# A recommendation tower on one core: all engines' queues reordered to one chunk of lag, loops unrolled

## The chip, the cores and the metric

The kernel runs on one core of a Trainium2 chip. The metric is device time in microseconds (us): the median of several runs. A profile is of one execution, with a span of its own.

## The reference

For each of 512 examples, 26 rows of 64 numbers are gathered from 26 tables, projected to 128, normalized, mixed into 32 tokens and normalized again; a 33rd token comes from a dense part. The products of all pairs of tokens, with a linear layer and a normalization, give the features of a perceptron. Cut to what matters:

```python
x = layer_norm(dense_t @ Wd.T, gd, bd)
y = layer_norm(jnp.einsum('bnd,ed->bne', sparse_t, Ws), gs, bs)
y = layer_norm(jnp.einsum('bne,pn->bep', y, Wsi), gsi, bsi)
T = jnp.concatenate([x[:, None, :], jnp.swapaxes(y, 1, 2)], axis=1)
Z = jnp.einsum('bnd,bmd->bnm', T, T)
z = layer_norm(Z[:, TRIL_I, TRIL_J] @ Wl.T, gl, bl) * mask     # 384 of 512 kept
h = jnp.concatenate([z, r_dense_t], axis=1)
h = jnp.maximum(h @ W_top1 + b_top1, 0.0)
h = jnp.maximum(h @ W_top2 + b_top2, 0.0)
y = h @ W_top3
```

All is float32.

## The kernel before

The batch is cut into four tiles t of 128 examples, and a tile into two halves of 64. The rows of a tile fill 13 groups of 128 rows in each half, so POOL issues 26 indirect gathers a tile (L288). The groups of both halves are worked on in pairs, and a tile in four chunks m = 0 to 3: chunk 0 has four pairs of groups, the others three. `rows` holds one tile; before it gathers chunk (t,m), POOL waits for `mix_done` of chunk (t-1,m+1), or of (t-1,3) for m = 3 (L284).

A chunk goes through these functions:

- TensorE `transpose_rows` (L356) into `p_rt`; ScalarE `rows_out` (L553) moves it out; TensorE `quad_rows` (L364) into `p_q`.
- VectorE `scale_rows`: product and sum (L838, L841); ScalarE `row_root` (L564); VectorE's reciprocal (L843) and scaling of the rows (L845).
- TensorE `mix_tables` (L372) into `p_mix`; ScalarE `mix_move` (L558), two halves; TensorE `widen` (L382) into `p_y`, two halves; ScalarE `square` (L585), two halves.
- VectorE `token_variance` (L851), ScalarE `token_root` (L590), VectorE `make_tokens` (L857, L862).
- TensorE `token_products` (L393), ScalarE `gram_move` (L570) into `grams`.

Of `p_rt`, `p_q`, `p_mix`, `p_y` and `p_g` there is one each. When a tile's four chunks are in `grams`, its top follows: VectorE `features` and `pair_features` (L871, L877, L883), TensorE `turn_features` (L405 to L409), ScalarE `features_out`, TensorE `interact` in four blocks (L420, L422), ScalarE `interactions_out` (L635, L637), VectorE `sum_squares` (L887), TensorE `feature_variance` (L430), ScalarE `feature_root`, VectorE `invert_deviation` (L892), TensorE `top1` in four blocks (L437), VectorE `first_layer` (L900, L903), ScalarE `relu1`, TensorE `top2` (L447), `relu2`, `top3` (L456), `outputs`.

Weights are prepared in between, in tiles 0 and 1: `dense_share` and `dense_move` four times, `top_bias` (L341), `turn_bias` (L348), `extra_weights` (L331, L333), and on ScalarE `scale_top`, `add_bias`, `scale_pairs` (L607) and `centre_extra`; on VectorE `pair_sums` and `extra_sums`.

The order is written by hand: each engine runs its own `step(t, m)` for all chunks and does its part in that order; semaphores hold it back until what it needs is there. In TensorE's step, transposes and quad are of chunk (t,m), mixing and widening of the chunk before, the token products of the third before; the top of a tile lies up to two tiles behind its chunks. Tiles 0 and 1 are written out, tiles 2 and 3 are a loop (`Fori`), and a tail written by hand follows.

## Time and profile before

| | us |
|---|---|
| median of 3 runs | 178.45 |
| lowest, highest | 178.10, 180.64 |
| profiled execution, span | 177.5 |
| TensorE busy in it | 153.7 |
| VectorE busy | 118.7 |
| POOL busy | 101.1 |
| ScalarE busy | 89.9 |

The span runs from the first to the last instruction. An engine is busy while one of its instructions runs; a matmul of TensorE is pipelined, so the next can start before one's row ends. PE is TensorE, DVE is VectorE, ACT is ScalarE. "Issue" is time in which an engine waited for nothing that the profile shows. A float32 `matmul` of the program shows as two passes.

### The profile page before, as it was taken

What the parts mean: (1) busy time and instruction counts of PE and PEld (TensorE: products, weight loads), DVE (VectorE), ACT (ScalarE), POOL (GpSimd) and SP (SyncE); (2) the same over time, 40 slices, a digit from 0 to 9 for tenths busy, and PEclk for the clock granted to TensorE, in tenths of its full rate; (3) what the DMA queues carried; (4) which work ended last, traced back from release to release, by engine and by line L of the source; (5) the groups of instructions that cost most, each with busy time, mean ns of one, the idle gap of its engine ahead of it and who ended that gap; (6) DMA issues with size and microseconds to landing.
All of it is one profiled execution on the core that took longest, in us unless ns stands there. A gap on an engine that the chain in (4) does not pass through costs nothing.

```text
span 177.5 us, 4366 instructions
## 1 busy us (share of the span) xinstructions
PE 153.7 (87%) x1798; PEld 114.6 (65%) x1798; DVE 118.7 (67%) x224; ACT 89.9 (51%) x201; POOL 101.1 (57%) x109
## 2 busy tenths in 40 slices
PE   2499796889699958875999999999999997989984
PEld 2244360758183655745979787696978764879972
DVE  2289896456858768933248889865888986675250
ACT  3014254555554758592256467655556766333242
POOL 3777777777777777777777777777774000000000
PEclk9999999686999969995699999999999999999999
DMA  5994601011111111111111110111111000000000
GB/s 107 382 350 140 213 17 30 22 33 22 30 28 30 29 29 29 26 25 26 33 23 33 22 33 22 33 25 29 29 23 22 0 0 4 0 4 0 0 4 0
DMA packets 5265, 8.46 MB, mean 48 GB/s; under 512 B 1889, under 2 KB 2273, under 8 KB 5122
## 3 DMA queue, kind: packets, MB, share of 16 engines
q0 software_dynamic: 3328, 3.41, 9.1%
q1 hardware_dynamic: 1922, 4.83, 7.9%
q8 instruction: 11, 0.18, 0.4%
q14 instruction: 4, 0.03, 0.1%
HBM read 8.23 MB, written 0.00 MB: 46 GB/s over the span
## 4 chain that ended last, share of the span: by engine, by line
POOL 33%; PE 28%; DVE 16%; issue 14%; ACT 5%; DMA 2%; DVEq 0%; ACTq 0%
POOL rows L288 33%; PE p_a L420 5%; PE p_y L382 3%; PE p_b L447 3%; PE p_mix L372 3%; DVE y_var L851 3%; PE p_q L364 2%; DVE tok L862 2%; DVE q_var L841 2%; PE p_mix L420 2%; DVE prod L838 2%; DVE z_sum L887 2%; PE p_g L393 2%; PE p_a L437 2%; DMA rows<-in_table,idx 1%
## 5 line engine op out<-in xcount | busy, mean ns | idle before, releaser
L288 POOL DMA_INDIRECT rows<-in_table,idx x104 | 100.5, 966 | 31.7 <-issue 31.4
L382 PE MATMUL p_y<-mix,ws_g 65*128 65x512 f32 x64 | 31.9, 622 | 0.9 <-DVE tok L862 0.9
L372 PE MATMUL p_mix<-proj,rows 128*128 128x192 f32 (+4 forms) x128 | 23.8, 336 | 0.0
L851 DVE TENSOR_REDUCE y_var<-sq 128x16 f32<-128x512 f32 x32 | 20.4, 675 | 3.8 <-ACT sq L585 3.8
L558 ACT ACTIVATE mix<-p_mix 64x512 f32<-64x512 f32 x32 | 18.8, 588 | 7.1 <-PE p_mix L372 6.6
L372 PEld LDWEIGHTS p_mix<-proj,rows 128*128 128x128 f32 x128 | 22.2, 217 | 0.1
L862 DVE TENSOR_TENSOR tok<-p_y,y_inv 128x512 f32<-128x512 f32 x32 | 20.6, 685 | 1.1
L356 PEld LDWEIGHTS p_rt<-setup_a_sb,rows 128*128 128x128 f32 x52 | 6.5, 151 | 21.1 <-issue 11.0
L356 PE MATMUL p_rt<-setup_a_sb,rows 128*128 128x128 f32 x52 | 9.5, 299 | 12.0 <-DMA rows<-in_table,idx 12.0
L585 ACT ACTIVATE sq<-p_y 128x512 f32<-128x512 f32 x32 | 17.8, 589 | 1.9 <-PE p_y L382 1.9
L382 PEld LDWEIGHTS p_y<-mix,ws_g 65*128 65x128 f32 x64 | 11.2, 196 | 10.2 <-issue 7.9
L553 ACT ACTIVATE rows_t<-p_rt 128x384 f32<-128x384 f32 (+1 forms) x16 | 8.2, 514 | 15.1 <-PE p_rt L356 15.0
L364 PE MATMUL p_q<-quad,rows_t 128*128 128x128 f32 x104 | 15.8, 294 | 0.0
L838 DVE TENSOR_TENSOR prod<-p_q,rows 128x384 f32<-128x384 f32 (+1 forms) x16 | 9.3, 578 | 9.4 <-PE p_q L364 9.1
L364 PEld LDWEIGHTS p_q<-quad,rows_t 128*128 128x128 f32 x104 | 14.4, 210 | 0.5 <-issue 0.5
L857 DVE RECIPROCAL y_inv<-y_std 128x32 f32<-128x32 f32 x16 | 5.6, 352 | 13.2 <-ACT y_std L590 13.2
L420 PEld LDWEIGHTS p_a<-zt,wp 128*128 128x128 f32 x96 | 13.0, 207 | 1.8 <-issue 1.7
L420 PE MATMUL p_a<-zt,wp 128*128 128x128 f32 x96 | 14.0, 292 | 0.0
L393 PE MATMUL p_g<-tok 128*32 128x34 f32 x1024 | 13.5, 199 | 0.4 <-DVE tok L862 0.3
L393 PEld LDWEIGHTS p_g<-tok 128*32 128x32 f32 x1024 | 11.1, 109 | 3.5 <-issue 1.2
L564 ACT ACTIVATE q_std<-q_var,first_sb 128x6 f32<-128x6 f32 (+1 forms) x16 | 4.8, 299 | 16.4 <-DVE q_var L841 16.4
L570 ACT ACTIVATE grams<-p_g 128x272 f32<-128x272 f32 x16 | 10.2, 636 | 2.8 <-PE p_g L393 2.6
(142 smaller groups left out, 212.8 us busy)
## 6 DMA issues: line engine op xcount, KB each, us to landing
rows<-in_table,idx POOLq DMA_INDIRECT x104, 2.4
w<-in_w_top SPq DMA_DIRECT2D x5, 256.0 KB, 3.4
wp<-in_w_pairs SPq DMA_DIRECT2D x1, 1024.0 KB, 9.1
dn<-in_dense SPq DMA_DIRECT2D x1, 512.0 KB, 4.9
w_d<-in_w_top_dense SPq DMA_DIRECT2D x1, 512.0 KB, 6.8
setup_a_sb<-in_setup_a SPq DMA_DIRECT2D x1, 503.0 KB, 5.8
setup_b_sb<-in_setup_b SPq DMA_DIRECT2D x1, 479.0 KB, 7.6
first_sb<-in_first SPq DMA_DIRECT2D x1, 144.5 KB, 2.2
```

Of the source, the lines that this page charges most:

```text
L288: pool.indirect_dma_start(out=rows[:, g, half, :], out_offset=None, in_=table, in_offset=bass.IndirectOffsetOnAxis(ap=idx[:, t, c:c + 1], ...
L356: mm = pe.transpose(p_rt[:, i * P:(i + 1) * P], rows[:, g, :, :].rearrange("p h d -> p (h d)"), ident)
L364: mm = pe.matmul(p_q[:, i * P:(i + 1) * P], rows_t[:, i, :], quad[:, :], start=True, stop=True)
L372: mm = pe.matmul(p_mix[:, lo:hi], rows[:, g, :, :].rearrange("p h d -> p (h d)"), proj[:, g, j0:j1, :], start=(i == 0), stop=(i == len(NEE ...
L382: pe.matmul(p_y[:, half * COLS:(half + 1) * COLS], ws_g[:, :], mix[:, half, :, :].rearrange("p b q -> p (b q)"), start=True, stop=True)\
L393: mm = pe.matmul(p_g[32 * j:32 * j + 32, s * GRAM:(s + 1) * GRAM], tok[:, m % 2, b, 2:GRAM], tok[:, m % 2, b, :], start=True, stop=True)
L420: pe.matmul(to[:, o * P:(o + 1) * P], wp[:, c, o * P:(o + 1) * P], zt[:, c, :], start=(c == 0), stop=False)
L558: act.activation(mix[0:D_SP, half, :, :].rearrange("p b q -> p (b q)"), p_mix[half * D_SP:(half + 1) * D_SP, :], ACT.Copy).then_inc(mix_ou ...
L585: act.activation(sq[:, half * COLS:(half + 1) * COLS], p_y[:, half * COLS:(half + 1) * COLS], ACT.Square, scale=float(PROJ) ** -0.5).then_ ...
L838: dve.tensor_tensor(prod[:, 0:k, :, :], p_q[:, 0:k * P].rearrange("p (g h d) -> p g h d", h=2, d=D_SP), here, ALU.mult).then_inc(prod_done, 1)
L851: dve.tensor_reduce(y_var[:, half * EX:(half + 1) * EX], sq[:, half * COLS:(half + 1) * COLS].rearrange("p (b q) -> p b q", q=PROJ), AX.X, ...
L862: dve.tensor_tensor(tok[:, m % 2, b, 2:GRAM], p_y[:, half * COLS:(half + 1) * COLS].rearrange("p (b q) -> p b q", q=PROJ), y_inv[:, b].uns ...
```

## The change

All three compute engines get a new order. A step now takes one chunk from its transposes to its squares: TensorE's transposes, quad, mixing and widening are all of (t,m), and the token products are of the chunk before. The top of tile t-1 is cut into pieces within the four steps of tile t: features in m = 0; turning and two blocks of `interact` in m = 1; the other two, one before and one behind quad, in m = 2; variance and `top1` in m = 3; `top2` and `top3` in m = 0 of the tile behind. VectorE's `scale_rows` is split, with the tokens' reciprocal between its parts. The preparation of the weights is placed anew between steps of tiles 0 and 1. The loops over tiles 2 and 3 are unrolled, and the tail is shorter. No instruction is added to or taken from the computation. The core of the diff; left out are the lines on `real`, `places` and indices:

```diff
@@ -219,12 +219,11 @@
 
 
 
-        def back(t, m, k):
-            return (t, m - k) if k <= m else (t - 1, m - k + CHUNKS)
+        def before(t, m):
...
                 mm.then_inc(out_done, 1)
 
             def step(t, m):
-                before, third = back(t, m, 1), back(t, m, 3)
-                if real(t):
-                    transpose_rows(t, m)
-                if m == 0 and isinstance(t, int) and t == 0:
+                u = t - 1
+                transpose_rows(t, m)
+                if t == 0 and m == 0:
                     dense_share(2)
-                if real(*before):
-                    mix_tables(*before)
-                if m == 1 and real(t - 2):
-                    feature_variance(t - 2)
-                if m == 0 and real(t - 2):
-                    interact(t - 2, [1, 2, 3])
-                if m == 2 and real(t - 2):
-                    top2(t - 2)
-                if real(t):
-                    quad_rows(t, m)
-                if real(*third):
-                    token_products(*third)
-                if m == 3 and real(t - 1):
-                    turn_features(t - 1)
-                if m == 1 and real(t - 2):
-                    top1(t - 2)
-                if m == 2 and real(t - 2):
-                    top3(t - 2)
-                if real(*before):
-                    widen(*before)
-                if m == 3 and real(t - 1):
-                    interact(t - 1, [0])
+                if m == 1 and real(u):
+                    turn_features(u)
+                if m == 2 and real(u):
+                    interact(u, [2])
+                if m == 3 and real(u):
+                    feature_variance(u)
+                quad_rows(t, m)
+                if m == 0 and real(u - 1):
+                    top2(u - 1)
+                if m == 1 and real(u):
+                    interact(u, [0, 1])
+                if m == 2 and real(u):
+                    interact(u, [3])
+                if m == 3 and real(u):
+                    top1(u, [0, 1, 2])
+                mix_tables(t, m)
+                if m == 3 and real(u):
+                    top1(u, [3])
+                if real(*before(t, m)):
+                    token_products(*before(t, m))
+                if m == 0 and real(u - 1):
+                    top3(u - 1)
+                widen(t, m)
 
             dense_share(0)
             pe.wait_ge(a_in, 16)
@@ -493,46 +492,34 @@
             dense_share(1)
             step(0, 0)
             dense_share(3)
-            pe.wait_ge(dense_out, 2)
-            step(0, 1)
             top_bias()
             pe.wait_ge(proj_ready, 2)
+            step(0, 1)
+            turn_bias()
             step(0, 2)
-            turn_bias()
+            extra_weights([0, 1])
             step(0, 3)
-            extra_weights([0, 1])
+            extra_weights([2, 3])
             step(1, 0)
-            extra_weights([2, 3])
+            pe.wait_ge(x_ready, TILES)
             step(1, 1)
             step(1, 2)
-            pe.wait_ge(x_ready, TILES)
-            step(1, 3)
             pe.wait_ge(top_ready, 3)
             pe.wait_ge(w2_in, 32)
-            with pe.Fori(2, TILES) as t:
+            step(1, 3)
+            for t in range(2, TILES):
                 for m in range(CHUNKS):
                     step(t, m)
 
-
             t, u = TILES - 1, TILES - 2
-            mix_tables(t, 3)
-            token_products(t, 1)
-            widen(t, 3)
-            token_products(t, 2)
-            interact(u, [1, 2])
             token_products(t, 3)
-            interact(u, [3])
-            top1(u, [0, 1])
+            top2(u)
             turn_features(t)
-            feature_variance(u)
-            top1(u, [2, 3])
+            top3(u)
             interact(t)
-            top2(u, [0])
             top1(t, [0, 1])
             feature_variance(t)
             top1(t, [2, 3])
-            top2(u, [1])
-            top3(u)
             top2(t)
             top3(t)
...
-            def step(t, m, early=None, between=None):
-
-                before, second, third = (back(t, m, k) for k in (1, 2, 3))
-                if real(t):
-                    rows_out(t, m)
-                if m == 0 and isinstance(t, int) and t == 0:
+                act.activation(y_sb[:, t * P:(t + 1) * P], to[0:1, 0:P], ACT.Copy).then_inc(out_put, 1)
+
+            def step(t, m, between=None):
+
+                u = t - 1
+                rows_out(t, m)
+                if t == 0 and m == 0:
                     dense_move(2)
-                if m == 1 and real(t - 2):
-                    feature_root(t - 2)
-                if real(*second):
-                    token_root(*second)
-                if real(*before):
-                    mix_move(*before)
-                if m == 0 and real(t - 2):
-                    interactions_out(t - 2)
-                if m == 2 and real(t - 2):
-                    relu2(t - 2)
-                if m == 3 and real(t - 1):
-                    features_out(t - 1)
-                if early:
-                    early()
-                if real(t):
-                    row_root(t, m)
-                if real(*third):
-                    gram_move(*third)
-                if m == 2 and real(t - 2):
-                    outputs(t - 2)
+                if m == 1 and real(u):
+                    features_out(u)
+                if m == 3 and real(u):
+                    feature_root(u)
+                if real(*before(t, m)):
+                    token_root(*before(t, m))
+                put_dense_token(t, m)
+                row_root(t, m)
+                if m == 2 and real(u):
+                    interactions_out(u)
+                if m == 0 and real(u - 1):
+                    relu2(u - 1)
+                mix_move(t, m)
+                if real(*before(t, m)):
+                    gram_move(*before(t, m))
+                if m == 0 and real(u - 1):
+                    outputs(u - 1)
+                square(t, m)
+                if m == 3 and real(u):
+                    relu1(u)
                 if between:
                     between()
-                if real(*before):
-                    put_dense_token(*before)
-                    square(*before)
-                if m == 1 and real(t - 2):
-                    relu1(t - 2)
 
             dense_move(0)
             dense_move(1)
-            step(0, 0)
-            step(0, 1, lambda: dense_move(3))
+            step(0, 0, lambda: dense_move(3))
             bias_move()
-            step(0, 2, lambda: scale_top(0), lambda: scale_top(1))
-            step(0, 3, lambda: scale_top(2), lambda: add_bias(0))
-            step(1, 0, lambda: add_bias(1))
-            step(1, 1, lambda: scale_pairs(0), lambda: scale_pairs(1))
-            step(1, 2, centre_extra, lambda: scale_pairs(2))
-            step(1, 3, lambda: scale_pairs(3), lambda: [add_bias(2), add_bias(3)])
-            with act.Fori(2, TILES) as t:
+            step(0, 1, lambda: [scale_top(0), scale_top(1)])
+            step(0, 2, lambda: [scale_top(2), add_bias(0), add_bias(1)])
+            step(0, 3, lambda: [add_bias(2), add_bias(3)])
+            step(1, 0, lambda: [centre_extra(), scale_pairs(0), scale_pairs(1), scale_pairs(2), scale_pairs(3)])
+            for m in range(1, CHUNKS):
+                step(1, m)
+            for t in range(2, TILES):
                 for m in range(CHUNKS):
                     step(t, m)
 
             t, u = TILES - 1, TILES - 2
-            token_root(t, 2)
-            mix_move(t, 3)
-            gram_move(t, 1)
-            put_dense_token(t, 3)
-            square(t, 3)
-            gram_move(t, 2)
             token_root(t, 3)
             gram_move(t, 3)
-            interactions_out(u)
+            relu2(u)
             features_out(t)
-            feature_root(u)
-            relu1(u)
+            outputs(u)
             interactions_out(t)
             feature_root(t)
-            relu2(u)
             relu1(t)
-            outputs(u)
             relu2(t)
             outputs(t)
 
@@ -830,15 +800,19 @@
                 dve.tensor_tensor(bias1[:, :], p_b[:, :].rearrange("p (h c) -> p h c", c=P)[:, :, 0], b1, ALU.add)\
                     .then_inc(bias_ready, 1)
 
+            def row_variance(t, m):
+
+                k, g0 = len(PAIRS[m]), PAIRS[m][0]
+                dve.wait_ge(q_done, n(t, m))
+                dve.tensor_tensor(prod[:, 0:k, :, :], p_q[:, 0:k * P].rearrange("p (g h d) -> p g h d", h=2, d=D_SP),
+                                  rows[:, g0:g0 + k, :, :], ALU.mult).then_inc(prod_done, 1)
+                dve.wait_ge(prod_done, n(t, m))
+                dve.tensor_reduce(q_var[:, 0:k, :], prod[:, 0:k, :, :], AX.X, ALU.add).then_inc(q_red, 1)
+
             def scale_rows(t, m):
 
                 k, g0 = len(PAIRS[m]), PAIRS[m][0]
                 here = rows[:, g0:g0 + k, :, :]
-                dve.wait_ge(q_done, n(t, m))
-                dve.tensor_tensor(prod[:, 0:k, :, :], p_q[:, 0:k * P].rearrange("p (g h d) -> p g h d", h=2, d=D_SP),
-                                  here, ALU.mult).then_inc(prod_done, 1)
-                dve.wait_ge(prod_done, n(t, m))
-                dve.tensor_reduce(q_var[:, 0:k, :], prod[:, 0:k, :, :], AX.X, ALU.add).then_inc(q_red, 1)
                 dve.wait_ge(q_rooted, n(t, m))
                 dve.reciprocal(q_inv[:, 0:k, :], q_std[:, 0:k, :]).then_inc(q_inverted, 1)
                 dve.wait_ge(q_inverted, n(t, m))
...
+            def invert_token_deviation(t, m):
                 dve.wait_ge(y_rooted, n(t, m))
                 dve.reciprocal(y_inv[:, :], y_std[:, :]).then_inc(y_inverted, 1)
+
+            def make_tokens(t, m):
                 dve.wait_ge(y_inverted, n(t, m))
                 free_after(dve, gram_done, n(t, m) - 2)
                 for half in range(2):
...
             def step(t, m, between=None):
 
-                before, second = (back(t, m, k) for k in (1, 2))
-                if real(*second):
-                    make_tokens(*second)
-                if m == 1 and real(t - 2):
-                    invert_deviation(t - 2)
-                if real(t):
-                    scale_rows(t, m)
-                if m == 0 and real(t - 2):
-                    sum_squares(t - 2)
-                if m == 1 and real(t - 2):
-                    first_layer(t - 2)
-                if m == 2 and real(t - 1):
-                    features(t - 1)
+                u, prior = t - 1, before(t, m)
+                if real(*prior):
+                    token_variance(*prior)
+                row_variance(t, m)
+                if real(*prior):
+                    invert_token_deviation(*prior)
+                scale_rows(t, m)
+                if real(*prior):
+                    make_tokens(*prior)
+                if m == 0 and real(u):
+                    features(u)
+                    pair_features(u)
+                if m == 2 and real(u):
+                    sum_squares(u)
+                if m == 3 and real(u):
+                    invert_deviation(u)
+                    first_layer(u)
                 if between:
                     between()
-                if real(*before):
-                    token_variance(*before)
-                if m == 2 and real(t - 1):
-                    pair_features(t - 1)
 
             dve.wait_ge(b_in, 16)
             selectors()
@@ -931,27 +907,23 @@
             dense_token(1)
             step(0, 0)
             make_proj(LAST_OF[0] + 1, GROUPS)
-            dense_token(2)
-            step(0, 1, lambda: pair_sums([0]))
-            step(0, 2, finish_bias)
-            step(0, 3, lambda: pair_sums([1, 2, 3]))
-            step(1, 0, lambda: dense_token(3))
-            step(1, 1, extra_sums)
+            step(0, 1, lambda: [dense_token(2), pair_sums([0])])
+            step(0, 2, lambda: [finish_bias(), pair_sums([1])])
+            step(0, 3, lambda: [pair_sums([2, 3]), dense_token(3)])
+            step(1, 0, extra_sums)
+            step(1, 1)
             step(1, 2)
+            dve.wait_ge(share_ready, HT)
             step(1, 3)
-            dve.wait_ge(share_ready, HT)
-            with dve.Fori(2, TILES) as t:
+            for t in range(2, TILES):
                 for m in range(CHUNKS):
                     step(t, m)
-            t, u = TILES - 1, TILES - 2
-            make_tokens(t, 2)
+            t = TILES - 1
             token_variance(t, 3)
+            invert_token_deviation(t, 3)
             make_tokens(t, 3)
             features(t)
             pair_features(t)
-            sum_squares(u)
-            invert_deviation(u)
-            first_layer(u)
             sum_squares(t)
             invert_deviation(t)
             first_layer(t)
```

## Rows read from the trace of the kernel before

**Rows 1.** The page: TensorE's busy time, its granted clock in tenths, the chain that ended last.

```profile
PE 153.7 (87%) x1798; PEld 114.6 (65%) x1798; DVE 118.7 (67%) x224; ACT 89.9 (51%) x201; POOL 101.1 (57%) x109
...
PEclk9999999686999969995699999999999999999999
...
POOL 33%; PE 28%; DVE 16%; issue 14%; ACT 5%; DMA 2%; DVEq 0%; ACTq 0%
```

**Rows 2.** Waits of TensorE: engine, line, waited for, us in total, times, longest.

```profile
PE p_rt L356 <- DMA rows<-in_table,idx: 12.0, 7, 3.0
```

**Rows 3.** Timeline of POOL: start, length (us), instruction, idle before; first to last gather.

```profile
3.42 1.09 POOL L288 DMA_INDIRECT rows<-in_table,idx  x1 [0.28 <-POOL idx L275]
...
79.43 0.94 POOL L288 DMA_INDIRECT rows<-in_table,idx  x1 [0.30 <-issue]
...
134.35 0.94 POOL L288 DMA_INDIRECT rows<-in_table,idx  x1 [0.30 <-issue]
```

**Rows 4.** Timeline of TensorE, tiles 0 to 2 (same columns).

```profile
18.49 1.05 PE L364 MATMUL p_q<-quad,rows_t 128*128 128x128 f32 x8
...
22.55 0.52 PE L356 MATMUL p_rt<-setup_a_sb,rows 128*128 128x128 f32 x3 [1.28 <-DMA rows<-in_table,idx]
...
26.75 2.73 PE L341 MATMUL p_b<-w,setup_b_sb 128*1 128x512 f32 x6
...
39.47 2.20 PE L372 MATMUL p_mix<-proj,rows 128*128 128x96 f32 x8
...
54.35 1.88 PE L331 MATMUL p_b<-wp,m_sel 128*66 128x512 f32 x4
...
57.16 0.55 PE L356 MATMUL p_rt<-setup_a_sb,rows 128*128 128x128 f32 x3
...
81.81 1.11 PE L356 MATMUL p_rt<-setup_a_sb,rows 128*128 128x128 f32 x4 [3.00 <-DMA rows<-in_table,idx]
```

**Rows 5.** Timeline of all engines, the last tile's end.

```profile
148.95 1.96 PE L382 MATMUL p_y<-mix,ws_g 65*128 65x512 f32 x4 [0.94 <-DVE tok L862]
...
155.86 1.31 DVE L871 STREAM_TRANSPOSE zb<-grams 128x1088 f32<-128x1088 f32 x1 [1.54 <-ACT grams L570]
...
157.67 0.62 DVE L883 COPY zp<-zb 128x512 f32<-128x512 f32 x1
...
161.15 1.06 PE L420 MATMUL p_mix<-zt,wp 128*128 128x128 f32 x8
```

**Rows 6.** Timeline, 20 to 60 us and 133 to 139 us: rows moved; quad to scaled rows.

```profile
23.11 0.49 ACT L553 ACTIVATE rows_t<-p_rt 128x384 f32<-128x384 f32 x1 [1.69 <-PE p_rt L356]
...
135.42 0.83 PE L364 MATMUL p_q<-quad,rows_t 128*128 128x128 f32 x6
...
136.29 0.56 DVE L838 TENSOR_TENSOR prod<-p_q,rows 128x384 f32<-128x384 f32 x1
...
137.47 0.30 ACT L564 ACTIVATE q_std<-q_var,first_sb 128x6 f32<-128x6 f32 x1 [1.23 <-DVE q_var L841]
...
138.03 0.56 DVE L845 TENSOR_TENSOR rows<-rows,q_inv 128x384 f32<-128x384 f32 x1
```

**Rows 7.** Timeline: mixing, its move, and one widening up to the next transposes.

```profile
22.91 1.26 PE L372 MATMUL p_mix<-proj,rows 128*128 128x160 f32 x8
...
24.20 1.21 ACT L558 ACTIVATE mix<-p_mix 64x512 f32<-64x512 f32 x2 [0.60 <-PE p_mix L372]
...
137.27 1.98 PE L382 MATMUL p_y<-mix,ws_g 65*128 65x512 f32 x4
...
139.09 0.49 PE L356 MATMUL p_rt<-setup_a_sb,rows 128*128 128x128 f32 x3
```

**Rows 8.** Timeline: 24 passes of the first top layer; one scaling of pair weights.

```profile
127.31 2.94 PE L437 MATMUL p_a<-zc,w 128*128 128x128 f32 x24
130.10 1.88 PE L382 MATMUL p_y<-mix,ws_g 65*128 65x512 f32 x4
...
59.95 0.80 ACT L607 ACTIVATE wp<-wp,small 128x512 f32<-128x512 f32 x1
```

More of the change, by code:

```diff
@@ L212, in dlrm_tower @@
         block = ctx.enter_context(nc.Block())
-        def back(t, m, k):
-            return (t, m - k) if k <= m else (t - 1, m - k + CHUNKS)
+        def before(t, m):
+            return (t, m - 1) if m else (t - 1, CHUNKS - 1)
         def real(t, m=0):
-            return not isinstance(t, int) or 0 <= t < TILES
+            return t >= 0
         def n(t, m=0):
@@ L233, in free_after @@
         def free_after(eng, sem, count):
-            if not isinstance(count, int) or count > 0:
+            if count > 0:
                 eng.wait_ge(sem, count)
         def places(t):
-            last = isinstance(t, int) and t == TILES - 1
+            last = t == TILES - 1
             return (p_mix, p_rt, zc_last, h1_last) if last else (p_a, p_b, zc_loop, h1_loop)
@@ L400, in turn_features @@
                 pe.wait_ge(zb_made, t + 1)
-                if isinstance(t, int) and t == 0:
+                if t == 0:
                     pe.wait_ge(wf_ready, 1)
@@ L405, in turn_features @@
                 pe.transpose(to_b[0:EXTRA, 0:P], zb[:, 0:EXTRA], ident)
-                pe.matmul(to_b[0:1, 0:P], ones[:, 0:1], xt[:, bass.ds(t * P, P)], start=True, stop=True)
+                pe.matmul(to_b[0:1, 0:P], ones[:, 0:1], xt[:, t * P:(t + 1) * P], start=True, stop=True)
                 for c in range(PAIR_CHUNKS):
@@ L415, in interact @@
                 pe.wait_ge(zt_out, t + 1)
-                if isinstance(t, int) and t == 0:
+                if t == 0:
                     pe.wait_ge(pairs_ready, PAIR_CHUNKS)
@@ L574, in put_dense_token @@
             def put_dense_token(t, m):
-                if isinstance(t, int):
-                    act.wait_ge(x_ready, t + 1)
-                src = xt[:, bass.ds(t * P, P)].rearrange("p (j s) -> p s j", j=4)[:, m * SLOTS:(m + 1) * SLOTS, :]
+                act.wait_ge(x_ready, t + 1)
+                src = xt[:, t * P:(t + 1) * P].rearrange("p (j s) -> p s j", j=4)[:, m * SLOTS:(m + 1) * SLOTS, :]
                 act.activation(tok[:, m % 2, :, 0].rearrange("p (s j) -> p s j", j=4), src, ACT.Copy)\
@@ L853, in token_variance @@
                                       AX.X, ALU.add).then_inc(y_red, 1)
-            def make_tokens(t, m):
+            def invert_token_deviation(t, m):
                 dve.wait_ge(y_rooted, n(t, m))
                 dve.reciprocal(y_inv[:, :], y_std[:, :]).then_inc(y_inverted, 1)
+            def make_tokens(t, m):
                 dve.wait_ge(y_inverted, n(t, m))
@@ L902, in first_layer @@
                 dve.wait_ge(h1_scaled, t + 1)
-                dve.tensor_tensor(h1_pre[:, :, :], h1_pre[:, :, :], h1_dense[:, :, bass.ds(t * P, P)], ALU.add)\
+                dve.tensor_tensor(h1_pre[:, :, :], h1_pre[:, :, :], h1_dense[:, :, t * P:(t + 1) * P], ALU.add)\
                     .then_inc(h1_summed, 1)
             def step(t, m, between=None):
-                before, second = (back(t, m, k) for k in (1, 2))
-                if real(*second):
-                    make_tokens(*second)
-                if m == 1 and real(t - 2):
-                    invert_deviation(t - 2)
-                if real(t):
-                    scale_rows(t, m)
-                if m == 0 and real(t - 2):
-                    sum_squares(t - 2)
-                if m == 1 and real(t - 2):
-                    first_layer(t - 2)
-                if m == 2 and real(t - 1):
-                    features(t - 1)
+                u, prior = t - 1, before(t, m)
[15 more added lines that the diff above has]
+                    first_layer(u)
                 if between:
                     between()
-                if real(*before):
-                    token_variance(*before)
-                if m == 2 and real(t - 1):
-                    pair_features(t - 1)
             dve.wait_ge(b_in, 16)
```

1 line of the change is left out of this document (removed).

## Prediction

> **What bounds the kernel now.** I read four views, in this order. The page first: TensorE is busy for 87% of the span, but the chain that ended last gives its largest share, 33%, to the gathers on POOL [rows 1]. The waits of TensorE say the same from the other side: seven times it stood still for gathered rows, 12.0 us in all, 3.0 at the longest [rows 2]. POOL's timeline explains it: 104 gathers, the first at 3.42 and the last at 134.35 us, one every 1.25 us, and none of them waits for an engine [rows 3]. A chunk's last gather lands some 2.4 us after its start (79.43 to the transpose at 81.81 [rows 3, 4]), so the rows of chunk (3,3) are there at 134.35 + 2.4 = 136.7 and no order of the engines brings them earlier. A tile needs 26 x 1.25 = 32.5 us of POOL. The engines keep up, since each step of TensorE holds work of three or four chunks: it transposes chunk (t,m), mixes (t,m-1), multiplies the tokens of (t,m-3). While one chunk's square roots travel through VectorE and ScalarE, TensorE does another's work. At the end, 177.5 - 136.7 = 40.8 us pass after the last landing, for what is left of chunk (3,3) and the tops of tiles 2 and 3.
>
> **What the change removes.** With one chunk of lag in place of three, and tile 2's top nearly done inside tile 3's steps, the end is shorter. From the start of step (3,3) I follow one chain. Its widening starts 7.05 after the step's start (worked out below). From the last widening to the features is 155.86 - 148.95 = 6.91; the features take 157.67 + 0.62 - 155.86 = 2.43; turning and moving them is about 2.3 (I take 4.7 from features to interactions; the 5.29 of before holds 0.5 of tile 2's first layer). From the last tile's interactions to the end it is 177.5 - 161.15 = 16.35 [rows 5]. Sum: 7.05 + 6.91 + 4.7 + 16.35 = 35.0 us. If step (3,3) could start at 136.7, the kernel would end at 171.7, 5.8 us earlier.
>
> **What it adds: a step that waits for itself.** Now `transpose_rows`, `quad_rows`, `mix_tables` and `widen` of the same chunk stand in one step of TensorE's queue, and the next step's transposes are queued behind `widen`. So the length of a step is that chunk's whole way through four engines and back:
> transposes to the move of the rows, 23.11 - 22.55 = 0.56 [rows 4, 6]; the move and handing over, 0.53; quad to the scaled rows, 138.03 + 0.56 - 135.42 = 3.17, and 0.04 to hand over [rows 6]; mixing to its move, 24.20 - 22.91 = 1.29, then the first half of the move, 0.6, and 0.04; widening to the next transposes, 139.09 - 137.27 = 1.82 [rows 7]. Together 8.05 us for three pairs of groups. A fourth pair (m = 0) lengthens the six instructions that grow with it by about a third each, 0.8 in all: 8.85. The floor of a tile is 8.85 + 3 x 8.05 = 33.0 us, already over POOL's 32.5.
>
> Then what is placed in the gaps. A matmul pass costs (130.10 - 127.31)/24 = 0.116 [rows 8]; a block of `interact` is ten passes, 1.15, one of `top1` six, 0.70. The gap between quad and mixing is 4.31 - 1.10 - 0.77 = 2.4 us: `top2` (16 passes, 1.9), two blocks of `interact` (2.3) or three of `top1` (2.1) are hidden in it, at nothing. What isn't hidden:
> - Every step: token products wait for tokens that VectorE starts only when the rows are scaled, 1.25 into the mixing, and need 0.75 to 0.9, so widening starts 0.15 late.
> - m = 0: `top3`'s four passes stand before widening, +0.45; and ScalarE has `relu1` of the step before (0.63) ahead of moving the rows, +0.6. 10.05.
> - m = 1: `turn_features` stands before quad and waits for the features. VectorE starts those when the gram of the tile's last chunk is moved, which stands behind both halves of the mix: about 3.1 after mixing starts, and 2.43 long. With 4.35 from mixing to the step's end they are ready 1.2 into step 1, turning is eight passes, 1.0, and quad starts at 2.3 in place of 1.1. +1.2: 9.4.
> - m = 2: one block of `interact` before quad, +0.35: 8.55.
> - m = 3: the fourth block of `top1` between mixing and products, +0.65: 8.8.
> A tile takes 10.05 + 9.4 + 8.55 + 8.8 = 36.8 us, 4.3 more than POOL, and 9.2 a step, where the old order took 139.09 - 81.81 = 57.3 us for the seven steps from (2,0) to (3,3), 8.2 each [rows 4, 7].
>
> The beginning is worse. In step (0,0) quad runs at 18.49 [rows 4] and the rows are scaled 3.9 later. Mixing at 22.4 and widening (1.93 + 1.82) end at 26.2; `dense_share(3)` takes 1.9 and its move 0.6; `top_bias`, which waits for that move, 2.73 [rows 4]. Step (0,1) starts at 31.4, though its rows were there at 22.55 [rows 4]: the old order mixed (0,0) behind the transposes of (0,1). From there the steps follow each other. (0,1) 8.3; `turn_bias` 1.0; (0,2) 8.7, with `scale_top` twice on ScalarE ahead of moving the rows; half of `extra_weights` 1.8; (0,3) 8.5; its other half 57.16 - 54.35 = 2.8 [rows 4]: step (1,0) starts at 62.5. It takes 9.0. In (1,1) ScalarE's `centre_extra` waits for `extra_sums`, which VectorE now does behind the features; four `scale_pairs` of 0.7 to 0.8 [rows 8] follow, and moving the rows of (1,1) is queued behind all of them, at about 6.0 in place of 0.56. Quad and so mixing are that late: 13.6. With 8.5 and 8.8 tile 2 starts at 102.4, where it started at 81.81 [rows 4]. POOL, one tile ahead and gated by the mixing of the tile before, pauses at places but its rows lie ready: they're no longer what anyone waits for.
>
> **The sum.** Tile 2 to 102.4 + 36.8 = 139.2; (3,0) to (3,2) 28.0, so step (3,3) starts at 167.2; and 35.0: 202.2. TensorE's clock fell to its lower level, 1.2 GHz, in four stretches of the old order [rows 1], after it had stood idle; mixing then took 2.20 in place of 1.26 [rows 4, 7]. The short steps of tile 0 leave TensorE idle for about a third of the time; I take 2 us for it. That is 204 for a profiled execution. The one of before has a span of 177.5 where the runs' median is 178.45: I add 1. **205 us.**
>
> That a loop is unrolled I cost at nothing: at the loop's turn the trace shows tile 3's steps following at TensorE's usual pace, and its idle time for anything but gathers is small [rows 2].
>
> **A rule beside the rows.** The Trainium skill, Runtime: NRT & Kernel Launch, Instruction fetch mechanics, says that a taken branch can leave the window of fetched instructions and stall, which is why kernels prefer to be unrolled. By it the change would win a stall at each turn of the loop. The old trace shows none between tiles 2 and 3, so it takes nothing off the sum.
>
> **The rivals.**
> - *The steps keep pace with POOL.* Were the chain within a step under 7.5 us, and ScalarE's weight scaling hidden, step (3,3) would start at 136.7 and the end be 171.7, about 172.5 for the median: faster. For it: in the old order TensorE has 12 us of waits for gathers to give [rows 2]. Against it: 8.05 is a sum of measured hand-overs, and a step must fall under 7.5 + 2.5/4, as a tile has 32.5. It decides from a tile of under 32.5; mine is 36.8.
> - *The losses only eat the gain.* If step (3,3) starts 5.8 us after its rows, at 142.5, both cancel: 178 to 180. That needs nearly all of the early delay gone (tile 2 from about 84) and tiles at no more than the old order's pace.
> - *The clock falls within the steps.* Each step now has idle gaps of 0.5 to 2.4 us. A step at the lower level costs 0.94 more in mixing, some 0.7 in quad, 0.9 or more in widening: 2.5. If half of the 16 steps run so, 8 x 2.5 - 2 = 18 more: 223. Against it: the old stretches at the lower level all followed a wait for a gather. The Trainium skill, TensorE: Matmul & The Clock Gate, A second HAM failure mode, tells of a kernel in which short idles between groups of matmuls made the clock go to and fro; by that, this rival would hold.
>
> **Bounds and chances.** Low: the inserted work costs nothing in tiles 2 and 3 (3.8 and 3.0 off) and half in tiles 0 and 1 (some 4), no loss of clock (2), `scale_pairs` a microsecond cheaper: 14 off, 191, and I say 190. High: four steps more at the lower clock, 10 us: 215, and I say 216. Forecast (190 to 212) 0.75; clock 0.12; pace kept 0.09; cancelling 0.04. The range 190 to 216 leaves out the last two and half of the clock's. About 2% is what a measurement of this kernel can tell from no change: faster 0.09, same 0.04, slower 0.87.
>
> **What would show it.** TensorE's first transposes of (0,1) near 31, of (1,0) near 62, of (2,0) near 102, of (3,0) near 139 and (3,3) near 167; its waits on gathers nearly gone, and in their place waits of quad on ScalarE's moved rows (longest in (1,1)) and of mixing on VectorE's scaled rows; POOL's share of the chain under a tenth; TensorE busy for about 75%; from the start of (3,3) to the end 35. I am wrong if transposes start as their rows land, or if steps in tiles 2 and 3 average under 8.3 us.

## The result: 25% longer, beyond the forecast's range

The changed kernel took 225.66 us in the median, against 178.91 for the kernel before in the same comparison. Two of its four executions, at 226.61 and 228.51 us, count as slow ones, so the ratio and, from here on, every difference go by the fast executions of each kernel, whose median is 223.62 us for this one. The ratio is 1.247, with a 95% interval of 1.235 to 1.260. The forecast was 205, range 190 to 216: the direction and its cause hold, the size doesn't. The profiled execution has a span of 222.9 us (device time 224.7).

The page of the changed kernel, with the lines that answer to [rows 1]:

```profile
PE 174.4 (78%) x1798; PEld 126.8 (57%) x1798; DVE 119.2 (54%) x224; ACT 93.7 (42%) x201; POOL 102.4 (46%) x109
...
PEclk9999569955587967589998899999996999988988
...
PE 61%; DVE 20%; ACT 12%; issue 3%; DMA 2%; SPq 1%; ACTq 0%
```

POOL's 33% of the chain are gone; 61% are TensorE's. TensorE's busy time grew from 153.7 to 174.4 us though it has the same 1798 matmul passes: the clock's row has a 5 or a 6 in 8 of its 40 slices, where it had one in 5 (and a slice is now 5.6 us long, not 4.4). Its waits (who waited, for whom, us in total, times, longest) have changed places too, as against [rows 2]:

```profile
PE p_mix L371 <- DVE rows L819: 19.2, 12, 3.2
PE p_q L363 <- ACT rows_t L540: 7.6, 10, 1.3
...
PE p_b L404 <- ACT wf L587: 2.7, 1, 2.7
```

No wait for gathered rows is left. In their place are mixing, which waits for the scaled rows 12 times, and quad, which waits for the moved rows 10 times. POOL, whose gathers waited for no other engine before [rows 3], now waits for the mixing, here 14.21 us:

```profile
98.06 0.94 POOL L287 DMA_INDIRECT rows<-in_table,idx  x1 [14.21 <-PE p_mix L371]
```

The steps can be read off TensorE's timeline. Most of these rows are a step's first transposes (`p_rt`); those at 18.18, 22.45, 50.66, 54.16 and 57.74 are a quad, two mixings, a widening and the first half of `extra_weights`:

```profile
18.18 1.05 PE L363 MATMUL p_q<-quad,rows_t 128*128 128x128 f32 x8
22.45 2.50 PE L371 MATMUL p_mix<-proj,rows 128*128 128x160 f32 x8 [3.22 <-DVE rows L819]
...
35.67 0.55 PE L355 MATMUL p_rt<-setup_a_sb,rows 128*128 128x128 f32 x3
...
45.20 0.84 PE L355 MATMUL p_rt<-setup_a_sb,rows 128*128 128x128 f32 x3
...
50.66 2.50 PE L371 MATMUL p_mix<-proj,rows 128*128 128x96 f32 x8 [2.39 <-DVE rows L819]
...
54.16 3.78 PE L381 MATMUL p_y<-mix,ws_g 65*128 65x512 f32 x4
57.74 3.62 PE L330 MATMUL p_b<-wp,m_sel 128*66 128x512 f32 x4
61.15 0.85 PE L355 MATMUL p_rt<-setup_a_sb,rows 128*128 128x128 f32 x3
...
74.03 0.66 PE L355 MATMUL p_rt<-setup_a_sb,rows 128*128 128x128 f32 x4
...
84.61 0.49 PE L355 MATMUL p_rt<-setup_a_sb,rows 128*128 128x128 f32 x3
...
100.37 0.49 PE L355 MATMUL p_rt<-setup_a_sb,rows 128*128 128x128 f32 x3
...
118.20 0.60 PE L355 MATMUL p_rt<-setup_a_sb,rows 128*128 128x128 f32 x4
...
156.42 0.60 PE L355 MATMUL p_rt<-setup_a_sb,rows 128*128 128x128 f32 x4
...
185.92 0.49 PE L355 MATMUL p_rt<-setup_a_sb,rows 128*128 128x128 f32 x3
```

Beside the forecast:

| start of step | forecast | measured | difference |
|---|---|---|---|
| (0,1) | 31.4 | 35.7 | 4.3 |
| (1,0) | 62.5 | 74.0 | 11.5 |
| (2,0) | 102.4 | 118.2 | 15.8 |
| (3,0) | 139.2 | 156.4 | 17.2 |
| (3,3) | 167.2 | 185.9 | 18.7 |
| end | 202.2 | 222.9 | 20.7 |

Tile 2 took 156.42 - 118.20 = 38.2 us, where 36.8 was forecast; from (3,3) to the end 37.0, where it was 35.0. The large differences are at the front. Three stretches of the span (length; busy time of TensorE, of its weight loads, of VectorE, ScalarE and POOL; granted clock; DMA share; GB/s):

```profile
16.00:118.20 102.20, 79.24 (x728) 52.70 (x727) 52.61 (x98) 43.91 (x90) 57.10 (x59) 0.78 0.15 33
118.20:185.90 67.70, 58.58 (x762) 46.61 (x761) 42.17 (x75) 35.31 (x80) 34.91 (x36) 0.95 0.11 20
185.90:222.90 37.00, 26.66 (x289) 22.66 (x287) 15.67 (x24) 11.16 (x26) 0.00 (x0) 0.91 0.00 1
```

From 16.0 to 118.2 us the mean granted clock is 0.78. With two levels, 1 and 0.5, that is 2 x 0.22 x 102.2 = 45 us at 1.2 GHz.

### The profile page after: what moved, and what is told of

Its sections match the earlier page's. It is cut to its first block, busy times and chain, and to the rows that moved or that the text cites. A ratio compares the mean times of both kernels' runs of the same rounds, so it can differ in the third digit from the quotient of the medians.

```text
span 222.9 us, 4265 instructions
## 1 busy us (share of the span) xinstructions
PE 174.4 (78%) x1798; PEld 126.8 (57%) x1798; DVE 119.2 (54%) x224; ACT 93.7 (42%) x201; POOL 102.4 (46%) x109
## 4 chain that ended last, share of the span: by engine, by line
PE 61%; DVE 20%; ACT 12%; issue 3%; DMA 2%; SPq 1%; ACTq 0%
PE p_y L381 13%; PE p_mix L371 12%; PE p_q L363 7%; PE p_g L392 5%; PE p_a L419 5%; DVE rows L819 3%; DVE q_var L810 3%; DVE prod L807 3%; PE p_b L446 3%; PE p_b L330 2%; DMA dn<-in_dense 2%; ACT rows_t L540 2%; DVE zb L847 2%; PE p_mix L419 2%; PE p_a L307 2%
## 5 line engine op out<-in xcount | busy, mean ns | idle before, releaser
L287 POOL DMA_INDIRECT rows<-in_table,idx x104 | 101.9, 979 | 64.4 <-PE p_mix L371 34.2
L371 PE MATMUL p_mix<-proj,rows 128*128 128x192 f32 (+4 forms) x128 | 26.2, 357 | 19.2 <-DVE rows L819 19.2
L825 DVE TENSOR_REDUCE y_var<-sq 128x16 f32<-128x512 f32 x32 | 21.6, 684 | 32.3 <-ACT sq L571 32.2
L381 PE MATMUL p_y<-mix,ws_g 65*128 65x512 f32 x64 | 35.4, 679 | 0.7 <-ACT mix L545 0.7
L545 ACT ACTIVATE mix<-p_mix 64x512 f32<-64x512 f32 x32 | 18.9, 592 | 37.7 <-PE p_mix L371 37.3
L363 PE MATMUL p_q<-quad,rows_t 128*128 128x128 f32 x104 | 17.9, 319 | 7.6 <-ACT rows_t L540 7.6
L571 ACT ACTIVATE sq<-p_y 128x512 f32<-128x512 f32 x32 | 19.1, 597 | 10.4 <-PE p_y L381 9.9
L363 PEld LDWEIGHTS p_q<-quad,rows_t 128*128 128x128 f32 x104 | 15.3, 221 | 10.8 <-ACT rows_t L540 10.3
L381 PEld LDWEIGHTS p_y<-mix,ws_g 65*128 65x128 f32 x64 | 11.9, 206 | 10.8 <-issue 6.4
L392 PE MATMUL p_g<-tok 128*32 128x34 f32 x1024 | 14.6, 210 | 3.5 <-DVE tok L838 3.5
L392 PEld LDWEIGHTS p_g<-tok 128*32 128x32 f32 x1024 | 12.5, 119 | 6.5 <-DVE tok L838 4.3
L847 DVE STREAM_TRANSPOSE zb<-grams 128x1088 f32<-128x1088 f32 x4 | 5.2, 1312 | 9.3 <-ACT grams L557 9.3
L819 DVE TENSOR_TENSOR rows<-rows,q_inv 128x384 f32<-128x384 f32 (+1 forms) x16 | 9.5, 591 | 0.5
L810 DVE TENSOR_REDUCE q_var<-prod 128x6 f32<-128x384 f32 (+1 forms) x16 | 9.4, 586 | 0.6
```

The lines of the kernel that those rows point to most:

```text
L287: pool.indirect_dma_start(out=rows[:, g, half, :], out_offset=None, in_=table, in_offset=bass.IndirectOffsetOnAxis(ap=idx[:, t, c:c + 1], ...
L363: mm = pe.matmul(p_q[:, i * P:(i + 1) * P], rows_t[:, i, :], quad[:, :], start=True, stop=True)
L371: mm = pe.matmul(p_mix[:, lo:hi], rows[:, g, :, :].rearrange("p h d -> p (h d)"), proj[:, g, j0:j1, :], start=(i == 0), stop=(i == len(NEE ...
L381: pe.matmul(p_y[:, half * COLS:(half + 1) * COLS], ws_g[:, :], mix[:, half, :, :].rearrange("p b q -> p (b q)"), start=True, stop=True)\
L392: mm = pe.matmul(p_g[32 * j:32 * j + 32, s * GRAM:(s + 1) * GRAM], tok[:, m % 2, b, 2:GRAM], tok[:, m % 2, b, :], start=True, stop=True)
L545: act.activation(mix[0:D_SP, half, :, :].rearrange("p b q -> p (b q)"), p_mix[half * D_SP:(half + 1) * D_SP, :], ACT.Copy).then_inc(mix_ou ...
```

## The experiments

Three theories stood against each other. *Chain*: a step is long because it holds one chunk's whole way. *Clock*: the idle time within such steps brings TensorE to 1.2 GHz. *Placing*: the weights' preparation and the unrolled code cost by themselves.

### The old order, unrolled (a1)

```diff
-            with pe.Fori(2, TILES) as t:
+            for t in range(2, TILES):
```

The same on ScalarE and VectorE.

> The old order, with nothing changed but the three loops over tiles 2 and 3, which are written out. Theory (the order makes the loss): within 1% of the kernel before, 177 to 180 us. Rival (unrolled code costs, for instance in fetching instructions): a good part of the 47 us is already here, over 190 us.

Measured: 178.85 us, ratio 1.0008 (0.9968 to 1.0049). Unrolling neither costs nor gives anything that this comparison could tell. The Trainium skill (Runtime: NRT & Kernel Launch, Instruction fetch mechanics) warns of stalls at taken branches. If this kernel's three loops had any, they did not lengthen it by more than the interval allows, under 1 us.

### The gaps filled (a2)

```diff
+            def fill(to, count):
+                for _ in range(count):
+                    pe.matmul(to[:, 0:P], ident, same_half, start=True, stop=True)
...
+                if (t, m) == (1, 1):
+                    fill(p_q, 18)
+                elif (t, m) != (0, 0) and (m != 1 or t == 0):
+                    fill(p_q, 2)
                 if m == 1 and real(u):
                     turn_features(u)
...
                 quad_rows(t, m)
+                fill(p_rt, 12 if (t, m) == (0, 0) else 9 if t == 0 or (t, m) == (1, 0) else 5 if m == 2 else 0)
```

> The changed kernel, with matmuls on constants put where TensorE waits inside a step: 2 passes' worth (2 matmuls) between transposes and quad, 9 matmuls (18 passes, 2.1 us at the full clock) between quad and mixing in tile 0 and step (1,0), 5 in m = 2, 12 in step (0,0), 18 ahead of the turning in step (1,1). Their outputs are never read and no real work is left out. TensorE gets 150 matmuls more to do. Clock theory: stretches at 1.2 GHz, 58 of 223 us by the mean granted clock of 0.87, lengthen the chain by some 15 us, and come from idle time; with it filled the clock is above 0.95 and the time 205 to 211 us in spite of the added work. Rival (steps are long by their hand-overs alone and the clock costs little): 222 to 230 us.

Measured: 209.04 us, 14.6 less, with 105 matmuls (210 passes; the expectation had miscounted them) more to do. The mean clock of the profiled execution is 0.975 in place of 0.87, and its span 207.9 in place of 222.9 us. Its clock in slices, its longest kind of wait, and the first transposes of (0,1), (1,0) and (2,0):

```profile
PEclk9999999979999999999999999999999999979987
```

```profile
PE p_mix L371 <- DVE rows L829: 5.9, 13, 1.0
```

```profile
31.05 0.55 PE L355 MATMUL p_rt<-setup_a_sb,rows 128*128 128x128 f32 x3
...
63.16 0.66 PE L355 MATMUL p_rt<-setup_a_sb,rows 128*128 128x128 f32 x4
...
104.42 0.60 PE L355 MATMUL p_rt<-setup_a_sb,rows 128*128 128x128 f32 x4
```

These starts are 31.05, 63.16 and 104.42, where the forecast had 31.4, 62.5 and 102.4. With the clock held up, the sum of the chains is right to 2.0 us up to tile 2, and to 5.7 us over the span (207.9 against 202.2). So the clock is the part that was mis-sized: some 15 us of the time hang on it.

### Weight preparation moved (a3)

```diff
-            top_bias()
             pe.wait_ge(proj_ready, 2)
             step(0, 1)
...
                 quad_rows(t, m)
+                if t == 0 and m == 1:
+                    top_bias()
...
+                if t == 1 and m == 0:
+                    scale_pairs(0)
+                    scale_pairs(1)
                 row_root(t, m)
+                if t == 0 and m == 1:
+                    bias_move()
+                if t == 1 and m == 0:
+                    scale_pairs(2)
+                    scale_pairs(3)
...
-            bias_move()
...
-            step(1, 0, lambda: [centre_extra(), scale_pairs(0), scale_pairs(1), scale_pairs(2), scale_pairs(3)])
+            step(1, 0, centre_extra)
```

> The changed kernel, with two pieces of weight preparation moved: the top bias product from ahead of step (0,1) to between its quad and its mixing, with its move behind the row root, and the four scalings of pair weights from behind the squares of (1,0) into ScalarE's waits of the same step. Theory of the prediction (both stand on the chain): (0,1) starts 3 us earlier, step (1,1) takes 13 in place of 15.8 us, in all 5 to 6 us less, 217 to 221 us. Rival (they are hidden, or the clock eats it): no change, 223 to 228 us.

Measured: 218.04 us, ratio to the kernel before 1.2225 (1.215 to 1.230), so 5.6 less than the changed kernel, as expected. Step (0,1) starts at 32.60 in place of 35.67, and (1,1) takes 13.3 in place of 15.8 us. Placing is real, but an eighth of the loss. How it acts in the changed kernel is seen in step (1,1), rows of all engines:

```profile
86.95 0.68 ACT L587 ACTIVATE wf<-p_b,small 66x512 f32<-66x512 f32 x1 [1.54 <-DVE small L795]
87.54 2.92 ACT L593 ACTIVATE wp<-wp,small 128x512 f32<-128x512 f32 x4
...
87.78 0.40 PE L404 MATMUL p_b<-setup_a_sb,zb 128*66 128x128 f32 x1 [2.67 <-ACT wf L587]
...
90.36 0.47 ACT L540 ACTIVATE rows_t<-p_rt 128x384 f32<-128x384 f32 x1
...
90.88 1.65 PE L363 MATMUL p_q<-quad,rows_t 128*128 128x128 f32 x6 [1.14 <-ACT rows_t L540]
```

ScalarE makes `wf` at 86.95 and scales the pair weights for 2.9 us; only then, at 90.36, does it move the rows that TensorE had transposed at 84.61, 5.75 into the step, where the prediction had about 6.0, and quad starts at 90.88.

### Next transposes ahead of the widening (a4)

```diff
-                transpose_rows(t, m)
+                if (t, m) == (0, 0):
+                    transpose_rows(t, m)
...
+                if (t, m) != (TILES - 1, CHUNKS - 1):
+                    transpose_rows(*((t, m + 1) if m < CHUNKS - 1 else (t + 1, 0)))
                 widen(t, m)
```

`rows_out` is moved likewise on ScalarE, from the head of the step to behind `mix_move`.

> The changed kernel, with one overlap of chunks given back: the transposes of the next chunk stand ahead of this chunk's widening, and the move of its rows ahead of the squares. Theory (a step is one chunk's way through four engines): transposes and move, 0.56 + 0.53 us, leave the chain of each of the 15 steps: 12 to 18 us less, 207 to 213 us. Rival (TensorE's work, not the chain, sets the step): 220 to 226 us.

Measured: 214.99 us, 8.6 less (12 to 18 expected). The expectation of each step 1.1 us shorter failed in the later tiles: from (2,0), at 109.08, to (3,0), at 147.22, are 38.1 us, no less than before the edit. Steps (2,1) and (2,2) of it show why:

```profile
117.85 0.55 PE L355 MATMUL p_rt<-setup_a_sb,rows 128*128 128x128 f32 x3
...
122.24 0.30 PE L404 MATMUL p_b<-setup_a_sb,zb 128*66 128x128 f32 x1 [2.12 <-DVE zp L865]
...
129.79 0.55 PE L355 MATMUL p_rt<-setup_a_sb,rows 128*128 128x128 f32 x3
...
130.18 1.88 PE L381 MATMUL p_y<-mix,ws_g 65*128 65x512 f32 x4
...
131.90 1.06 PE L419 MATMUL p_a<-zt,wp 128*128 128x128 f32 x8
...
133.01 0.83 PE L363 MATMUL p_q<-quad,rows_t 128*128 128x128 f32 x6
```

In (2,2) transposes and rows are ready early now (129.79), but behind the widening (130.18) stands the block of `interact` (131.90) that used to lie in the gap between transposes and quad. It is no longer hidden, and quad starts at 133.01, 2.8 after the widening's start, where 1.8 would do. What I took off the chain, the work placed in that gap put back. In (2,1) it is worse: (2,0) became 2.1 us shorter, but the features of tile 1 then came no earlier, so turning them waited 2.12 us in place of 0.89, the matmuls behind that wait ran at the lower clock for a while, and (2,1) took 11.9 in place of 9.6 us. The gain came from tiles 0 and 1: (2,0) starts 9.1 us earlier.

### All three (b1)

> The changed kernel with all three edits: fills in the gaps, weight preparation moved, next transposes ahead of the widening. If the parts added up it would be 225.7 - 16.6 - 7.6 - 10.7 = 191 us. Since part of what a3 and a4 won came from less time at the lower clock, which the fills already win: 194 to 201 us. Tiles 2 and 3 should still take 36 us or more each, since a4's tile 2 took 38.1 us. Over 204 us would mean that the early start of the steps is eaten by VectorE.

Measured: 203.28 us, ratio 1.138 (1.129 to 1.147), above the 194 to 201 that I expected. With the differences as given here, the sum of the parts is 223.6 - 14.6 - 5.6 - 8.6 = 194.8. Beyond what the fills bring, the other two edits win 5.8 us (209.0 - 203.3), where alone they had won 5.6 and 8.6. That a good part of these was time at the lower clock, which the fills win too, is likely but was not measured. A second cause can be read from its profile (of its longest execution, 206.05 us). Tile 2 starts at 96.52, which is 7.9 earlier than with the fills alone, but step (2,1) lasts from 105.55 to 118.61, 13.1 us in place of 9.5. As in a4, whose profile shows the same in a step of 11.9 us, turning the features waits for VectorE:

```profile
109.78 0.42 PE L404 MATMUL p_b<-setup_a_sb,zb 128*66 128x128 f32 x1 [1.96 <-DVE zp L883]
```

So where a tile's first step is shorter, it's the features that hold its second: VectorE begins them only when the last gram is moved (in a4 it stood idle for 2.87 us for that).

### The old order with its idle time filled (c1)

Matmuls on constants behind `top_bias` (8), `turn_bias` (3), the first `extra_weights` (6), and steps (1,1) (8), (1,2) (6) and (1,3) (12), in the unrolled old order.

> The old order unrolled, with matmuls on constants, never read, put behind the steps of tiles 0 and 1 where TensorE then waited for gathers: 8, 3, 6, 8, 6 and 12 of them. Nothing real is left out. By the clock theory the stretches at 1.2 GHz go (granted clock from 0.96 to 0.99 or more), but POOL's gathers bound those tiles, so only the lag of step (3,0) behind its rows, about 1 us, can be won: 176 to 178.5 us. Rival (the old order hides the clock wholly): no change, 178 to 180 us. Rival (the added matmuls collide with transposes): 180 us and more.

Measured: 179.85 us, ratio 1.003 (0.9988 to 1.0072), with a granted clock of 0.990 in its profile, against 0.952. The 176 to 178.5 that I expected did not come: the rival "no change" holds. What the old order may have lost to its 17 us at the lower level (2 x 0.048 x 177.5) was no more than the added matmuls cost, to within the interval. The gathers on POOL still have the largest share of the chain that ended last, 47%.

### One part of the change alone: mixing in its own step (u2)

```diff
                 quad_rows(t, m)
...
+                mix_tables(t, m)
...
+                widen(t, m)
-                if real(*before):
-                    mix_tables(*before)
-                if real(*before):
-                    widen(*before)
```

ScalarE's `mix_move` and `square` are of (t,m) as well, and VectorE makes the tokens of the chunk before behind `scale_rows`. The interactions and `top2` of a tile were set behind quad, to lie in the gap.

> The old order, unrolled, with one part of the change alone: mixing, its move, widening and squares are of the chunk whose rows the step transposes, with the tokens one chunk behind made behind the scaling. Token products stay three chunks late, the top of a tile up to two tiles late, and the preparation of the weights stays between the steps where it was (top bias behind step (0,1)). Theory (it is this chain within a step that makes the loss, by itself and by the clock it brings): steps of 8.3 us and more in place of 7.3 to 8.2, tile 2 at 36 us or more, clock under 0.93, 205 to 222 us. Rival (the tops in the gaps, or the new place of the weight preparation, make most of it): 180 to 192 us.

Measured: 229.2 us in one execution (the other took 234.78, so there is no interval), above the 205 to 222 expected and some 6 us more than the whole change. The granted clock is 0.85. The rival is out: neither the tops' new lag nor the weights' new place is needed for the loss. Its waits and the starts of (2,0) and (3,0), 38.6 us apart:

```profile
PE p_mix L372 <- DVE rows L831: 15.6, 9, 3.2
PE p_q L364 <- ACT rows_t L546: 11.8, 15, 1.3
PE p_y L382 <- ACT mix L551: 9.9, 16, 0.7
```

```profile
120.94 0.60 PE L356 MATMUL p_rt<-setup_a_sb,rows 128*128 128x128 f32 x4
...
159.57 0.60 PE L356 MATMUL p_rt<-setup_a_sb,rows 128*128 128x128 f32 x4
```

`widen` now waits 16 times, once in each step, for its move of the mix, since the token products of the change don't stand in that gap: here the change is the better one.

### That part, with its gaps filled (u3)

```diff
+                if (t, m) != (0, 0):
+                    fill(p_q, 2)
                 quad_rows(t, m)
+                fill(p_rt, 12 if (t, m) == (0, 0) else 9 if (t, m) < (0, 3) else 6 if (t, m) < (1, 3) else 0)
...
                 mix_tables(t, m)
+                fill(p_q, 3)
```

> The kernel before this one (the old order, with mixing and widening alone taken into the step of their own chunk, 232 us), with matmuls on constants, never read, in the waits inside a step: 2 ahead of quad, 12, 9 or 6 behind quad until step (1,2), 3 behind mixing. Nothing real is left out. It parts the two prices of that one edit: the chain within the step, and the lower clock that its idle time brings (granted clock 0.85). If the clock's part is as in the changed kernel, 16 to 22 us go: 209 to 217 us with a clock over 0.95. If the chain alone makes it, 226 to 234 us.

Measured: 205.97 us, ratio 1.148 (1.132 to 1.164), 23 us less, a little more than the 16 to 22 expected. The clock is at its upper level throughout:

```profile
PEclk9999999999999999999999999999999999999999
```

```profile
98.52 0.60 PE L356 MATMUL p_rt<-setup_a_sb,rows 128*128 128x128 f32 x4
...
137.57 0.60 PE L356 MATMUL p_rt<-setup_a_sb,rows 128*128 128x128 f32 x4
```

Steady tiles are no faster for it (39.0 us from (2,0) to (3,0)); 22.4 us were won before (2,0). So this one edit lengthens the profiled span from 177.5 to 227.4 us: 22.9 of the 50 through the clock (227.4 - 204.5), and 27.0 through the chain (204.5 - 177.5).

## Why the prediction was right in its direction and wrong in its size

**The bound of the kernel before: right.** POOL set the pace, TensorE's order hid the rest. c1 agrees from another side: a better clock gave nothing that could be measured.

**The chain within a step: right.** u2 and u3 show it as the cause by itself. Step (2,2) of the changed kernel, rows of all engines, answers to [rows 6, 7]:

```profile
138.60 0.49 PE L355 MATMUL p_rt<-setup_a_sb,rows 128*128 128x128 f32 x3
...
139.30 0.48 ACT L540 ACTIVATE rows_t<-p_rt 128x384 f32<-128x384 f32 x1
...
140.05 0.83 PE L363 MATMUL p_q<-quad,rows_t 128*128 128x128 f32 x6
...
140.92 0.56 DVE L807 TENSOR_TENSOR prod<-p_q,rows 128x384 f32<-128x384 f32 x1 [0.80 <-PE p_q L363]
...
142.66 0.56 DVE L819 TENSOR_TENSOR rows<-rows,q_inv 128x384 f32<-128x384 f32 x1
...
143.27 1.36 PE L371 MATMUL p_mix<-proj,rows 128*128 128x96 f32 x8 [1.27 <-DVE rows L819]
...
144.67 1.21 ACT L545 ACTIVATE mix<-p_mix 64x512 f32<-64x512 f32 x2 [1.13 <-PE p_mix L371]
...
145.46 1.98 PE L381 MATMUL p_y<-mix,ws_g 65*128 65x512 f32 x4
...
147.28 0.49 PE L355 MATMUL p_rt<-setup_a_sb,rows 128*128 128x128 f32 x3
```

Transposes to the next transposes: 147.28 - 138.60 = 8.68, against a forecast of 8.55. Quad to the scaled rows, 142.66 + 0.56 - 140.05 = 3.17, is what it was before. Mixing to widening is 2.19 here: tokens are made behind the scaled rows, so the products stand 1.3 into the mixing. The four steps of tile 2 took 10.8, 9.6, 8.7 and 9.1; forecast were 10.05, 9.4, 8.55 and 8.8.

**The inserted work and the beginning: right in mechanism.** `scale_pairs` ahead of the rows' move, `top_bias` ahead of (0,1) came as worked out; a3 takes them away again for 5.6 us. With the clock held, a2's starts of (0,1), (1,0) and (2,0) are within 2.0 us of the forecast.

**POOL as a bystander: right.** It waits for mixing, up to 14.2 us, and no engine waits for it.

**The clock: the term that failed.** "I take 2 us for it" should have been some 15. Of the 20.7 us in the table, 15.8 stand ahead of (2,0), and a2, whose granted clock up to there is 0.98, has only 2.0 of them; 1.6 more come in the last `top2` (below). Together that is 15.4, and the filled gaps took 15.0 us off the span. The other 5 us are small misses along the chain.

Two errors lie in the term. First, how much time: I had reasoned that in the old order each stretch at 1.2 GHz followed a wait for a gather, and that gaps of 0.5 to 2.4 us within steps would do little. But in tiles 0 and 1 these gaps come in every step, with nothing to put in, and 45 us of that stretch ran at the lower level. The old trace already spoke against me. One of its four stretches is that of the mixing at 39.47 [rows 4]: the granted clock is 1.00 from 37.3 to 39.6 us and 0.50 from 39.6 to 43.0, and the wait just ahead of it was short:

```profile
39.09 0.55 PE L356 MATMUL p_rt<-setup_a_sb,rows 128*128 128x128 f32 x3 [0.68 <-DMA rows<-in_table,idx]
```

Second, the price of a step there: I had 2.5 us. The rows at 50.66 and 54.16 show mixing at 2.50 (1.26 at full clock [rows 7]) and widening at 3.78 (1.98). Step (0,2) itself took 57.74 - 45.20 = 12.5 us where 8.7 was forecast, 3.8 more, and `extra_weights` behind it 3.62 in place of 1.88, so (0,3) starts 61.15 - 45.20 = 15.95 behind (0,2) in place of 10.5.

The rival "the clock falls within the steps", put at 223 us with a chance of 0.12, has the right mechanism. That its number also fits is in part luck: it prices the clock at 20 us and the rest of the forecast as it stands, and measured were 15 for the clock and 5 of small misses. The rule named beside it, of short idles between groups of matmuls that send the clock to and fro (the Trainium skill, TensorE: Matmul & The Clock Gate, A second HAM failure mode), agrees with this trace: 0.78 on the mean in that stretch, 0.98 up to (2,0) with the gaps filled (a2).

**The shorter end: half right.** From the start of (3,3) to the end 37.0 us were measured, 35.0 forecast, 177.5 - 139.09 = 38.4 before [rows 7]. Of the missing 2.0, 1.6 are in the last `top2`. Its 16 passes ran at the lower clock behind 2.2 us of idle time and took 3.63 us; in the old trace, where a block of tile 2's `top2` and its `top3` lay in that gap, they took 2.05. The row of its weight loads:

```profile
216.06 3.44 PEld L446 LDWEIGHTS p_rt<-h_last,w 128*128 128x128 f32 x16 [2.42 <-ACT h_last L633]
```

So from step (3,3) on the new order could win 3.4 us and won 1.4, while step (3,3) itself starts 185.92 - 139.09 = 46.8 us later.

No version tried here beats the kernel before.

## What to carry to other kernels

In a queue that runs in order, the lag between stages is what hides the hand-overs. Before shortening it to gain at the end, add up one item's whole way from the head of the step back to it, and compare that with what the bound allows: here a tile's four steps came to 33.0 us against 32.5, before anything was placed in them. And price the idle time of TensorE twice: once as waiting, and once as work done at half the clock behind it, where the chain runs through TensorE; if that chain can't be shortened, matmuls on constants in the gaps are worth a trial (14.6 us here); where another engine was the bound they gave nothing (c1).

## What was not expected of the hardware

- Between 45.2 and 61.2 us of the changed kernel a whole step ran at 1.2 GHz (granted clock 0.50, mixing 2.50 us, widening 3.78), though TensorE never stood idle for longer than 2.4 us in it or in the step before.
- Passes added to TensorE made a kernel faster by 7% (223.6 to 209.0) and by 10% (229.2 to 206.0).
- What the clock costs isn't told by its mean: 0.952 cost the old order nothing measurable, and 0.87 cost the new one some 15 us.
